# A recurrent layer woven between expert products: its input mixes as two stages of their own, its reciprocal in two halves

### What does this kernel compute?

```python
def _L2_attn_ref(x, time_decay, time_first, time_mix_key, time_mix_value, time_mix_receptance, Wk, Wv, Wr, Wo, bo):
    shifted = jnp.pad(x, ((0, 0), (1, 0), (0, 0)))[:, :-1]
    k_in = x * time_mix_key + shifted * (1.0 - time_mix_key)
    v_in = x * time_mix_value + shifted * (1.0 - time_mix_value)
    r_in = x * time_mix_receptance + shifted * (1.0 - time_mix_receptance)
    k = jnp.einsum('bth,oh->bto', k_in, Wk)
    v = jnp.einsum('bth,oh->bto', v_in, Wv)
    r = jax.nn.sigmoid(jnp.einsum('bth,oh->bto', r_in, Wr))
    td = jnp.exp(-jnp.exp(time_decay))
    def step(carry, kv):
        num, den = carry
        k_t, v_t = kv
        e = jnp.exp(time_first + k_t)
        out_t = (num + e * v_t) / (den + e)
        ek = jnp.exp(k_t)
        return ((td * num + ek * v_t, td * den + ek), out_t)
    ...
    return jnp.einsum('bth,oh->bto', r * wkv, Wo) + bo
```

### What does the change do?

`rk_in` is taken apart. A stage `rk_mix` holds the difference and the key's mix, the next, `rk_mix2`, the other two mixes, and only the third, `rk_in`, the products and what follows. The reciprocal of 512 columns becomes two stages of 256 columns. An item has nine stages instead of six; the instructions are otherwise the same, on the same tiles.

```diff
+                def s_key(n=n, u=u):
+                    at = step("rk_mix", n=n, y=sig["y2", n], over=sig["l1f_last"], prev=sig.get(("x2", n - 1)))
+                    at["d"] = tick("rk_vec")
+                    u["in"] = [tick("rk_vec")]
+                    at["t"], u["y"] = u["in"], at["y"]
+
+                def s_rest(n=n, u=u):
+                    at = step("rk_mix2", n=n, prev=u["in"][0])
+                    at["t"] = [tick("rk_vec"), tick("rk_vec")]
+                    u["in"] += at["t"]
+                    sig["Yfree", n] = at["t"][1]
+
                 def s0(n=n, u=u):
-                    at = step("rk_in", n=n, y=sig["y2", n], over=sig["l1f_last"], prev=sig.get(("x2", n - 1)))
-                    at["d"] = tick("rk_vec")
-                    at["in"], at["p"], at["mm"] = [], [], []
+                    at = step("rk_in", n=n)
+                    at["in"], at["p"], at["mm"] = u["in"], [], []
                     for _ in range(3):
-                        at["in"].append(tick("rk_vec"))
                         at["p"].append(RA.take())
                         at["mm"].append(tick("rk_mm"))
-                    sig["Yfree", n] = at["in"][2]
...
-                def s3(n=n, u=u):
-                    at = step("rk_rcp", prev=u["t"])
+                def s3(half, u=u):
+                    at = step("rk_rcp", half=half, prev=u["t"])
                     at["t"] = u["t"] = tick("rk_vec")
...
-                out_items.append(([("y2", n)], [s0, s1, s2, s3, s4, s5], ("x2", n)))
+                out_items.append(([("y2", n)], [s_key, s_rest, s0, s1, s2, lambda s3=s3: s3(0), lambda s3=s3: s3(1), s4, s5], ("x2", n)))
...
-                elif kind == "rk_in":
+                elif kind == "rk_mix":
                     n, D = at["n"], NM[:, 0:512]
                     Yc, Yh = ch(Y, n), YS[:, 4 * n:4 * n + 4, :]
                     w.wait_ge(*at["over"])
...
                     e.tensor_tensor(v4(D), Yc, Yh, ALU.subtract).then_inc(at["d"][0], 1)
                     w.wait_ge(*at["d"])
-                    for k, (mix_, dst) in enumerate((("mk", IK), ("mv", IV), ("mr", IR))):
-                        stt(v4(dst), v4(D), c(mix_), Yh, ALU.mult, ALU.add).then_inc(at["in"][k][0], 1)
+                    stt(v4(IK), v4(D), c("mk"), Yh, ALU.mult, ALU.add).then_inc(at["t"][0][0], 1)
+                elif kind == "rk_mix2":
+                    n, D = at["n"], NM[:, 0:512]
+                    w.wait_ge(*at["prev"])
+                    for k, (mix_, dst) in enumerate((("mv", IV), ("mr", IR))):
+                        stt(v4(dst), v4(D), c(mix_), YS[:, 4 * n:4 * n + 4, :], ALU.mult, ALU.add).then_inc(at["t"][k][0], 1)
+                elif kind == "rk_in":
                     w.wait_ge(*at["ek"])
                     w.wait_ge(*at["mm"][1])
...
                 elif kind == "rk_rcp":
                     w.wait_ge(*at["prev"])
-                    e.reciprocal(EE_, EE_).then_inc(at["t"][0], 1)
+                    part = EE_[:, 256 * at["half"]:256 * at["half"] + 256]
+                    e.reciprocal(part, part).then_inc(at["t"][0], 1)
```

### Where does the old version spend its time?

How to read it: one execution, slowest core, us unless ns; L and a number is a source line. 1 busy time by engine, 2 the same in 40 slices (tenths; PEclk the granted TensorE clock), 3 DMA queues, 4 the chain that set the end, 5 groups by cost and what they waited for, 6 DMA issues and landing times.

```text
span 1393.1 us, 26309 instructions
## 1 busy us (share of the span) xinstructions
PE 1246.6 (89%) x9327; PEld 963.9 (69%) x9327; DVE 853.9 (61%) x1809; ACT 666.4 (48%) x1346; POOL 268.6 (19%) x379
## 2 busy tenths in 40 slices
PE   6999871889999899998989999899999998898999
PEld 2555530458878789876778887588888754456777
DVE  4989678564556567566676565656554666764242
ACT  2665676445434234444444444234444376655553
POOL 5766100120004043320000022224310111100000
PEclk9999995999999999999999999999999999999999
DMA  8000010501132122105025002032120000000000
GB/s 315 2 1 2 2 76 0 204 1 62 76 129 86 58 76 82 41 20 204 1 78 230 1 14 62 19 100 69 32 90 1 1 2 2 2 1 1 0 16 16
DMA packets 42892, 75.69 MB, mean 54 GB/s; under 512 B 3848, under 2 KB 33808, under 8 KB 41872
## 3 DMA queue, kind: packets, MB, share of 16 engines
q1 hardware_dynamic: 38672, 65.62, 12.9%
q0 software_dynamic: 4096, 8.40, 2.0%
HBM read 59.72 MB, written 14.29 MB: 53 GB/s over the span
## 4 chain that ended last, share of the span: by engine, by line
PE 70%; DVE 15%; ACT 7%; issue 5%; DVEq 1%; DMA 1%; POOL 0%; ACTq 0%; SPq 0%; POOLq 0%
PE bank L1813 7%; PE bank L1802 7%; PE bank L1798 6%; PE bank L1857 5%; PE bank L1650 4%; PE bank L1577 3%; PE bank L1789 3%; PE bank L1867 3%; PE bank L1582 3%; PE bank L1584 2%; PE bank L1583 2%; PE bank L1782 2%; PE bank L1784 2%; PE bank L1783 2%; DVE SM L2242 2%
## 5 line engine op out<-in xcount | busy, mean ns | idle before, releaser
L2050 ACT ACTIVATE SC<-bank 128x512 f32<-128x512 f32 x192 | 114.3, 595 | 217.7 <-PE bank L1798 121.9
L2137 DVE SCALAR_TENSOR_TENSOR SC<-bank,SM,SC 128x512 f32<-128x512 f32 x128 | 95.8, 748 | 126.4 <-PE bank L1802 109.6
L1813 PE MATMUL bank<-A,SC 128*128 x1024 | 136.9, 277 | 7.2 <-DVE SC L2137 6.2
L1802 PE MATMUL bank<-X,SC 128*128 128x128 f32 x1024 | 136.4, 276 | 6.3 <-DVE SC L2420 5.8
L1798 PE MATMUL bank<-X,SC 128*128 128x128 f32 x1024 | 135.6, 275 | 2.7 <-ACT SC L2034 2.5
L1798 PEld LDWEIGHTS bank<-X,SC 128*128 128x128 f32 x1024 | 126.3, 192 | 15.9 <-issue 10.2
L1813 PEld LDWEIGHTS bank<-A,SC 128*128 128x128 f32 x1024 | 125.5, 192 | 16.5 <-issue 15.6
L1802 PEld LDWEIGHTS bank<-X,SC 128*128 128x128 f32 x1024 | 124.6, 192 | 8.3 <-DVE SC L2420 7.8
L1857 PE MATMUL bank<-A 128*128 128x128 f32 x736 | 100.3, 280 | 14.7 <-DVE A L2570 9.9
L1951 ACT ACTIVATE A<-bank,SM 128x128 f32<-128x128 f32 x256 | 73.5, 380 | 65.6 <-DVE SM L2242 65.3
L1857 PEld LDWEIGHTS bank<-A 128*128 128x128 f32 x736 | 90.2, 193 | 19.9 <-ACT A L2075 10.8
(11 more groups left out here) (324 smaller groups left out, 2524.6 us busy)
## 6 DMA issues: line engine op xcount, KB each, us to landing
A<-in_moe SPq DMA_DIRECT2D x36, 768.0 KB, 10.0
A<-xs SPq DMA_DIRECT2D x20, 256.0 KB, 3.8
ys<-A SPq DMA_DIRECT2D x20, 256.0 KB, 2.3
BW<-in_l1f SPq DMA_DIRECT2D x2, 2048.0 KB, 7.1
BW<-in_l2f SPq DMA_DIRECT2D x1, 3456.0 KB, 11.9
BW<-in_l1c SPq DMA_DIRECT2D x1, 3072.0 KB, 17.1
BW<-in_l3f SPq DMA_DIRECT2D x1, 2816.0 KB, 9.7
A<-in_l1c SPq DMA_DIRECT2D x1, 2560.0 KB, 8.6
```

The source lines that it names most:

```text
L1802: m = e.matmul(at["pu"].ap[:, cut(q)], wx[:, cut(4 + q)], x, start=True, stop=True)
L1813: m = e.matmul(o, at["h"].ap[:, cut(q)], W[:, bass.ds(r + (1024 + 128 * q), 128)], start=k == 0 and q == 0, stop=k == 1 and q == 3)
L2050: e.activation(at["h"].ap, at["pg"].ap, ACT.Gelu_apprx_tanh).then_inc(at["gelu"][0], 1)
L2137: return e.scalar_tensor_tensor(out=o, in0=a, scalar=s, in1=b, op0=o1, op1=o2)
```

### How fast was the old version?

| | |
|---|---|
| median of three runs | 1389.23 us (1388.17 to 1390.11) |
| the profiled execution | 1394.96 us, span 1393.1 us |
| PE busy | 1246.6 us, 89% of the span |
| DVE busy | 853.9 us, 61% |
| ACT busy | 666.4 us, 48% |
| chain that ended last | PE 70%, DVE 15%, ACT 7%, issue 5% |

### What did the forecast say?

Between 600 and 770 us, TensorE's products of the two expert layers, at full clock, were taken to set the pace. The terms 5.9 + 4.0 - 1.2 = 8.7 us less gave 1380.5 us, range 1376 to 1386.

### What happened to the run time?

About level: a run takes 0.42% less time than it did.

The kernel with the change takes 1384.04 us (median of five runs, 1382.12 to 1386.45), the kernel before in the same comparison 1390.11 us: 6.1 us less, ratio 0.9958, 95% interval 0.9942 to 0.9973. On another occasion, beside the experiments, it took 1384.63 us against 1390.19 us (twelve and 35 runs), ratio 0.9966 (0.9952 to 0.998). The profiled execution took 1386.45 us, its span is 1384.6 us.

The account below looks back on a forecast made before the run.

Parts of the forecast that it names:

- the term of the reciprocal's halves: At the copy queued behind the reciprocal on VectorE: half-reciprocals of about 1.7 us remove 4 of 5.3 us of TensorE waits.
- what is given back: At the experts' down products and expert products elsewhere, which the mixes may delay: 1.2 us lost again.
- the mixes ahead of the products: At the recurrent products: mixes issued one and two turns ahead remove nearly all of TensorE's 5.9 us wait.
- the 2.9 us that the experts' down products wait: Behind ScalarE's exponentials and table loads, still in one turn: this 2.9 us wait stays or grows a little.
- VectorE's work is the same: On VectorE in the recurrent layer: its work itself stays the same, spread over nine turns instead of six.
- The other side of the forecast: Expert layer's copies and gates late in more turns than freed, about 1 us each: 1394 us; chance of slower 0.03.

### Why was the prediction right, and by which step it was too high?

The prediction was 1380.5 us in a range of 1376 to 1386, faster with a chance of 0.91. The kernel takes 1384.04 us, faster by 6.1 us, where 8.7 us were forecast. The direction and the main mechanism hold. Of the 2.5 us that are missing, 1.1 us is in the term of the reciprocal's halves, which was taken too large, and 1.4 us in what is given back, which was taken too small.

**The main cause.** TensorE stood less for VectorE: it no longer waits for the recurrent layer's mixes (5.9 us less) nor for a copy that stood in VectorE's queue behind a whole reciprocal (2.9 us less, net). In the stretch where the recurrent layer is woven between the expert products, TensorE's listed waits fell from 15.8 to 7.2 us, and the stretch became 6.2 us shorter; the two parts of the change take away different waits. With the mixes alone ahead, the waits of the recurrent products went and the copy was still waited for (6.3 us, against 5.3 us before); with the reciprocal alone in halves, the copy's waits fell to 0.3 us and the products' 5.9 us stayed. Neither alone gives the result: the kernel takes 0.5 us and 3.4 us less, against 5.6 us for both on the same chip, and the stretch is 1.3 and 2.0 us shorter, against 6.3 us. (The intervals of the halves alone and of both overlap, 0.997 to 0.9992 and 0.9952 to 0.998; the stretches are far apart.) In the last three chunks each part alone saves 2.7 and 3.4 us, and both together 6.8 us.

**Step: the mixes ahead of the products take away nearly all of the 5.9 us.** Right. The products wait for nothing in the kernel after.

**Step: the halves take away 4 of the 5.3 us that the copy is waited for.** Right in kind, too large by 1.1 us: 2.9 us less net. The four waits of 1.25 us behind the reciprocal are all gone, but each chunk has a new one, of about 0.7 us in three chunks and 0.4 us in the last, in the turn of the scans. Its chain stands in the first chunk's timeline: VectorE waits 2.39 us for ScalarE, which in that turn has three exponentials and two table loads of 1.28 us before it can serve the expert layer; then eight scans, about 2.5 us, stand in the queue ahead of the copy. In the kernel before, this cost 0.84 us in each of three chunks at another instruction, the first expert down product behind the exponentials.

**Step: the 2.9 us that the experts' down products wait stay or grow a little.** Wrong in direction: 1.8 us. The three waits of 0.84 us went, their place taken by the 0.7 us at the copy; a single wait of 1.3 us in the last chunk is new, and it is there with the mixes alone too. In the trace the gate that it waits for (739.92 us) stands in VectorE's queue behind the scans and the three operations of the sums, and VectorE has had no pause since 733.79 us; no run takes this wait away.

**Step: VectorE's work is the same, spread over nine turns instead of six, and about 1.2 us is given back.** VectorE's work did stay the same (853.9 us before, 853.5 us after), but the price failed: measured, 2.6 us were given back, net of smaller waits that went. The last three chunks became 2.2, 3.1 and 1.5 us shorter; the first did not gain. In the first chunk another item's work falls into the same turns: the combine of the sparse layer ahead, with 2 us of VectorE work and transposes on TensorE behind it. VectorE was the limit there already: in the kernel before it was busy 14.41 of 14.54 us. Counted from the start of the stretch, TensorE is now ready for the combine's transposes 3.45 us sooner (at 18.72 us instead of 22.17), VectorE's operations for them end only 1.26 us sooner (at 21.16 us instead of 22.42), and the wait there grew from 0.4 to 2.6 us. Of the two parts, each on its own makes the first chunk longer (41.37 us before, 42.76 with the mixes alone, 42.79 with the halves alone); both together make it 41.90. The other side of the forecast, that late copies and gates outweigh the gain and the time is 1394 us, came true in this one chunk only.

**A term that was not in the sum: the clock.** Behind the wait of 2.6 us TensorE's granted clock was at half, 1.2 instead of 2.4 GHz, for some 3 us. From the transposes' start to the third product behind them took 4.10 us, where the same row of instructions behind a wait of 0.4 us, in the kernel before, took 2.71 us: 1.4 us more. The Trainium skill, "TensorE: Matmul & The Clock Gate", Part 1, names these two states of the clock, 1.2 GHz when idle and 2.4 GHz when busy; the trace shows both, a granted clock of 1.00 from 628 to 631 us and of 0.52 from 631 to 634 us, behind the wait. So this wait cost more than its own length.

**The sum as measured.** 5.9 us for the mixes; 2.9 us for the copy, net; against it 2.2 us more at the combine's transposes (2.6 less 0.4) and 1.4 us of slow clock; for it, 1.1, 0.7 and 0.2 us less in three smaller waits (the experts' down product, 2.9 to 1.8; the shared expert's down product, 1.1 to 0.4; issue). That makes 7.2 us; the stretch got 6.2 us shorter. The last 1.0 us lies outside the list of waits: TensorE's idle time in gaps too short for the list grew from 0.2 to 1.0 us, and its busy time from 143.3 to 145.0 us, of which 1.4 us are the slow clock and 0.3 us are not. These were not taken apart. Against the forecast: 5.9 + 2.9 - 2.6 = 6.2 us where 5.9 + 4.0 - 1.2 = 8.7 us stood, the 2.6 us being 2.2 + 1.4 + 1.0 less the 2.0 us of the smaller waits.

**The test of the missed step.** With both parts kept and the first chunk's item four places later in the list, so that the combine's operations come ahead of the mixes, the wait at the transposes and the slow clock went, the first chunk took 39.73 us instead of 41.90, and the kernel 1382.48 us against 1384.63 us for the change on the same chip. The intervals of those two times overlap, so this rests on the traces: the stretch took 150.89 us against 153.02 us, where two profiles of the change itself differ by 0.1 us. It did not bring the 4.0 us of the wait and the slow clock in full: 1.46 and 0.80 us of waits stood at other instructions beside the same block of scans, sums and reciprocals. The listed waits of the first chunk fell from 3.4 to 3.0 us only; what was won back is mainly the time at half clock.

### What carries over to other kernels?

Where one engine's long instruction or late input makes the bounding engine stand, putting the input a turn ahead or cutting the instruction pays what the waits show, but only in turns where the slower engine has room: look at its busy share from the start of its block to the end, not over the layer. If it is full there (14.41 of 14.54 us), a wait taken away comes back at the next instruction that needs it, and waits that merge into one can cost more than their sum (here 1.4 us of half clock). Before lengthening an item by stages, list what else falls into the turns that its heavy stages move to; here one item of another layer was enough to undo the first chunk's gain.

### What did the runs show of the hardware?

- One wait of 2.59 us (2.58 us with the mixes alone ahead, 2.14 us with the reciprocal alone in halves) was followed by a stretch at half clock, while many waits of up to 1.5 us in the same layer were not: the granted clock there is 1.00. The slow stretch cost about 1.4 us in the kernel with both parts, and went when that wait went.
- A reciprocal of 128 x 512 took 3343 ns, one of 128 x 256 1744 ns: 6.25 ns a column, and only 0.15 us more for two halves than for the whole. A multiplication or addition of 512 columns took 0.68 us, so the reciprocal costs about five of them.
- A switch of ScalarE's table took 1.28 us, and the activation behind it began at once (load at 620.46, activation at 621.75 us). The Trainium skill, "ScalarE: Activation LUTs", section "What ACT_TABLE_LOAD costs", gives 1283 ns for the load and a drain of about 1380 ns beside it. The trace agrees on the load and shows no such drain in ScalarE's queue here; what was measured, 1.28 us a switch, decides.
